# Mixture of experts: the last token tile of each sequence is taken out of the routing and run through all 16 experts

## What was changed

Tile 7 of each sequence leaves the routing. The router, its tables, the fetches and the gathers work on 14 token tiles (`NS`) in place of 16, so the number of slot tiles `NJT` goes from 79 to 71 and that of the gathers from 64 to 56. The two remaining tiles (256 tokens) have their own logits and choice inside the expert loop, and after it they go through all 16 experts (`dense_*`), each result added to `x` with its weight, which is zero for an expert that was not chosen.

The router starts when tiles 0 to 6 have left the attention. What remains of the attention for its last units (`weigh_v`, `turn_p`, `project`, `take_o`, `update`) moves to places within and behind the router's work. The transposes for the logits of tiles 0 to 3 of both sequences move into the attention loop (`gate_turn_early`). The gather buffer holds eight token tiles in place of four, and the adds of gathered rows sit in the expert loop from iteration 58 on (three token tiles) and between the experts of the dense part (nine token tiles), the last two behind it. The copy of each expert result from PSUM (`take_y`) goes from VectorE to ScalarE. The groups of two fetches and their limit of four groups ahead are as before, with the ring of rows counted on a shared semaphore.

```diff
+        TURN_AT, EARLY_TURNS = 6, 4
+
+        def outs(L, k):
+
+            return k + 1 + (min(max((k + 1) // 2 - TURN_AT + 1, 0), B * EARLY_TURNS) if L == "G" else 0)
...
-            for g in range(NG16 + 2):
+            for g in range(NG16 + 2 if L == "A" else NG16):
...
+                if L == "G" and 0 <= g - TURN_AT < 2 * EARLY_TURNS:
+                    gate_turn_early(pe, g - TURN_AT)
...
             if L == "G":
-                gate_colsum(pe)
-                gate_logits(pe, 2)
+                pe.wait_ge(s("sub_ready"), 2 * NG16 + done(L, "sub_ready"))
+                gate_turn(pe, 4)
                 gate_turn(pe, 5)
-                gate_logits(pe, 3)
+                pe.wait_ge(sem("H_in"), LOADS["H"])
+                for m in range(EARLY_TURNS):
+                    gate_logits(pe, m)
                 gate_turn(pe, 6)
+                weigh_v(2 * NG16 - 3)
+                gate_logits(pe, 4)
+                gate_logits(pe, 5)
+                gate_logits(pe, 6).then_inc(sem("H_table_ps"), 1)
+                turn_p(2 * NG16 - 2, HT)
+                project(NG16 - 2)
+                weigh_v(2 * NG16 - 2)
+                turn_p(2 * NG16 - 1, HT)
+                return weigh_v, project
...
+                exps(2 * NG16 - 1)
+                gate_copy(act, 4)
+                gate_copy(act, 5)
+                take_o(2 * NG16 - 3)
+                gate_copy(act, 6)
+                return take_pT, take_o
...
+        TB = HT - 1
+        NS = B * TB
+        SPARSE, LAST = slice(0, TB), slice(TB, HT)
+        tile_of = lambda i: i // TB * HT + i % TB
...
+        NJ = NS * P * TOP // P + NE
...
-        NFS, NBB = 4, 4
-        FIRST_T = NT // 2
-        NJT = (B * S * TOP + NE * (P - 1)) // P
+        NFS, NBB, RING = 4, 8, 16
+        FIRST_T = NS // 2
+        NJT = (NS * P * TOP + NE * (P - 1)) // P
         NJ1 = (FIRST_T * P * TOP + NE * (P - 1)) // P
         FETCH_AT = (0, *range(1, NJT, 2), NJT)
         FETCH_GROUPS = [range(a, b) for a, b in zip(FETCH_AT, FETCH_AT[1:])]
...
+        TURN7_AT, LOGITS7_AT, CHOOSE7_AT, EXP7_AT, WEIGH7_AT = 2, 4, 22, 30, 34
...
+        IN_LOOP = {58 + n: divmod(n, TOP) for n in range(3 * TOP)}
...
+        def gate_turn_early(pe, i):
+            n, b = divmod(i, B)
+            pe.wait_ge(sem("x_new"), i + 1 + done("G", "x_new"))
+            pe.wait_ge(sem("on_ready"), turned_early(i) - 1 + done("G", "on_ready"))
+            if i == 0:
+                pe.wait_ge(sem("H_in"), LOADS["H"])
+                for c in range(DC):
+                    nc.tensor.matmul(COLSUM, ones, pk["H"]["gate"][:, c * NE:(c + 1) * NE], start=c == 0, stop=c == DC - 1)
+            for c in range(DC):
+                mm = nc.tensor.transpose(ps[:, EARLY_BANK, (1 + c) * P:(2 + c) * P], x[:, n + b * HT, c * P:(c + 1) * P], ident)
+            mm.then_inc(sem("o_ps"), 1)
...
+        def moe_pe(pe, weigh_v, project):
             pe.wait_ge(sem("H_const"), 1)
             pe.wait_ge(sem("H_step"), 2)
-            ranks = ps[:, RANK_B, 0:NT * NE].rearrange("p (t e) -> p t e", t=NT)
-            nc.tensor.matmul(ranks, BEFORE16, MSEL, start=True, stop=False, skip_group_check=True)
-            nc.tensor.matmul(ranks[:, 1:, :], ONES16, MCUM[1][:, TPAD:TPAD + NT - 1, :], start=False, stop=True, skip_group_check=True)
-            nc.tensor.matmul(ps[:, COUNT_B, 0:2 * NE].rearrange("p (h e) -> p h e", h=2), ONES16,
-                             MCUM[1][:, TPAD + FIRST_T - 1:TPAD + NT:NT - FIRST_T, :], start=True,
+            nc.tensor.matmul(RANKS, BEFORE16, MSEL, start=True, stop=False, skip_group_check=True)
+            nc.tensor.matmul(RANKS[:, 1:, :], ONES16, MCUM[1][:, TPAD:TPAD + NS - 1, :], start=False, stop=True, skip_group_check=True)
+            nc.tensor.matmul(COUNTS.rearrange("p (h e) -> p h e", h=2), ONES16,
+                             MCUM[1][:, TPAD + FIRST_T - 1:TPAD + NS:NS - FIRST_T, :], start=True,
                              stop=True).then_inc(sem("H_table_ps"), 1)
-
-            for t in range(NT):
+            weigh_v(2 * NG16 - 1)
...
+            project(NG16 - 1)
...
+            def turn_last():
+                pe.wait_ge(sem("xn_ready"), NT + done("H", "xn_ready"))
+                pe.wait_ge(sem("xT_ready"), row_turn(TURN7_AT + 1) + done("H", "xT_ready"))
+                for c in range(DC):
+                    for b in range(B):
+                        mm = nc.tensor.transpose(DXT_PS[:, c, b * P:(b + 1) * P], XN7[:, b, c * P:(c + 1) * P], ident)
+                mm.then_inc(sem("xT_ps"), 1)
+
+            def logits_last():
+                pe.wait_ge(sem("xT_ready"), LAST_TURN + done("H", "xT_ready"))
+                pe.wait_ge(sem("aT_ready"), LOGITS7_AT + done("H", "aT_ready"))
+                for b in range(B):
+                    for c in range(DC):
+                        mm = nc.tensor.matmul(DLOGITS[:, b, :], MW["dxT"][:, c, b * P:(b + 1) * P],
+                                              pk["H"]["gate"][:, c * NE:(c + 1) * NE], start=c == 0, stop=c == DC - 1)
+                mm.then_inc(sem("H_table_ps"), 1)
+
+            def dense_gate_up(e):
+                if e < 2:
+                    pe.wait_ge(sem("H_act"), NJT)
+                else:
+                    pe.wait_ge(sem("H_act"), NJT + e - 1)
+                for k in range(2):
+                    for c in range(DC):
+                        mm = nc.tensor.matmul(ps[:, GU_B[e % 2], k * B * P:(k + 1) * B * P],
+                                              MB[:, e, (2 * c + k) * INTER:(2 * c + k + 1) * INTER], MW["dxT"][:, c, :],
+                                              start=c == 0, stop=c == DC - 1)
+                mm.then_inc(sem("H_gu_ps"), 1)
+
+            def dense_down(e):
+                pe.wait_ge(sem("H_act"), NJT + e + 1)
+                if e < 2:
+                    pe.wait_ge(sem("H_y"), NJT)
+                else:
+                    pe.wait_ge(sem("H_last_y"), B * (e - 1))
+                for b in range(B):
+                    mm = nc.tensor.matmul(ps[:, YT_B[e % 2], b * D:(b + 1) * D], MW["dact"][:, e % 2, b * P:(b + 1) * P],
+                                          MB[:, e, EW2:EW2 + D], start=True, stop=True)
+                mm.then_inc(sem("H_y_ps"), 1)
...
+                if j == TURN7_AT:
+                    turn_last()
+                if j == LOGITS7_AT:
+                    logits_last()
+            dense_gate_up(0)
             down(NJT - 1, at.pop(NJT - 1))
-
-        def moe_act(act):
+            for e in range(NE):
+                if e + 1 < NE:
+                    dense_gate_up(e + 1)
+                dense_down(e)
...
+            for i in range(0, 4):
+                normed(i)
+            take_pT(2 * NG16 - 2)
+            for i in range(4, 8):
+                normed(i)
+            take_o(2 * NG16 - 2)
+            for i in range(8, NS):
+                normed(i)
+            take_pT(2 * NG16 - 1)
+            take_o(2 * NG16 - 1)
...
+            norm_act(act, "H1", LAST)
...
+            def take_y(j):
+                i = j // 2
+                act.wait_ge(sem("H_y_ps"), j + 1)
+                if j % 2 == 0 and i >= 3:
+                    act.wait_ge(sem(f"H_out{i % 3}"), 16 * (i // 3))
+                nc.scalar.copy(MW["y"][:, i % 3, j % 2, :], ps[:, YT_B[j % 2], 0:D]).then_inc(sem("H_y"), 1)
+
+            def dense_squash(e):
+                act.wait_ge(sem("H_gu_ps"), NJT + e + 1)
+                if e >= 2:
+                    act.wait_ge(sem("H_act"), NJT + e - 1)
+                nc.scalar.activation(MW["dsg"][:, e % 2, :], ps[:, GU_B[e % 2], 0:B * P], ACT.Silu).then_inc(sem("H_silu"), 1)
...
+                if j:
+                    take_y(j - 1)
+                if j == TURN7_AT:
+                    act.wait_ge(sem("xT_ps"), LAST_TURN + done("H", "xT_ps"))
+                    nc.scalar.copy(MW["dxT"], DXT_PS).then_inc(sem("xT_ready"), 1)
+                if j == EXP7_AT:
+                    act.wait_ge(sem("H_step"), 9)
+                    nc.scalar.activation(MW["dpr"], MW["dpr"], ACT.Exp).then_inc(sem("p_ready"), 1)
...
+            weigh_sum(2 * NG16 - 1)
...
+            update(NG16 - 2)
+            update(NG16 - 1)
+            dve.wait_ge(sem("x_new"), NT + done("G", "x_new"))
+            norm_var_dve(dve, LAST)
+            norm_std_dve(dve, "H1", LAST)
+            for b in range(B):
+                t = TB + b * HT
+                ve.tensor_scalar(XN7[:, b, :], x[:, t, :], mean[:, t, :], rstd[:, t, :],
+                                 ALU.subtract, ALU.mult).then_inc(sem("xn_ready"), 1)
...
+            def dense_product(e):
+                dve.wait_ge(sem("H_silu"), NJT + e + 1)
+                if e >= 2:
+                    dve.wait_ge(sem("H_y_ps"), NJT + e - 1)
+                ve.tensor_tensor(MW["dact"][:, e % 2, :], MW["dsg"][:, e % 2, :], ps[:, GU_B[e % 2], B * P:2 * B * P],
+                                 ALU.mult).then_inc(sem("H_act"), 1)
+
```

(131 more changed lines are left out.)

232 lines of the change are left out of this document (118 added, 114 removed), and 14 rows, old and new, of the table TOTALS.

## The program it belongs to

```
x = x + jnp.tanh(g_xattn[3]) * _L3_xattn_ref(_layernorm(x, axis=-1), ctx_1024, ctx_1024, mask, fside, ...)
x = x + jnp.tanh(g_ffn[3]) * _L3_ffn_ref(_layernorm(x, axis=-1), gate_w, w1, w3, w2)
...
def _L3_ffn_ref(hidden_states, gate_w, w1, w3, w2):
    x = hidden_states.reshape(-1, h)                    # 2048 tokens, 256 columns
    logits = jnp.einsum('th,eh->te', x, gate_w)         # 16 experts
    probs = jax.nn.softmax(logits, axis=-1)
    topk_w, topk_idx = jax.lax.top_k(probs, 4)
    topk_w = topk_w / jnp.sum(topk_w, axis=-1, keepdims=True)
    scores = ...                                        # topk_w at its experts, 0 elsewhere
    g = jnp.einsum('th,ehi->tei', x, w1)                # 128 inner columns
    u = jnp.einsum('th,ehi->tei', x, w3)
    act = jax.nn.silu(g) * u
    expert_out = jnp.einsum('tei,eih->teh', act, w2)
    return jnp.einsum('teh,te->th', expert_out, scores)
```

## The kernel as it stood

| | us |
|---|---|
| device time, median of 3 runs | 1187.72 |
| lowest and highest run | 1183.86, 1188.93 |
| span of the profiled execution | 1185.5 |
| TensorE busy in the span | 1008.2 (85%) |
| VectorE, ScalarE, GpSimd busy | 775.9, 523.8, 458.9 |
| TensorE weight loads | 764.9 |

### One profiled run, no edit

How to read it: one execution, slowest core, us unless ns; L and a number is a source line. 1 busy time by engine, 2 the same in 40 slices (tenths; PEclk the granted TensorE clock), 3 DMA queues, 4 the chain that set the end, 5 groups by cost and what they waited for, 6 DMA issues and landing times.

```text
span 1185.5 us, 20174 instructions
## 1 busy us (share of the span) xinstructions
PE 1008.2 (85%) x7349; PEld 764.9 (65%) x7349; DVE 775.9 (65%) x2106; ACT 523.8 (44%) x1282; POOL 458.9 (39%) x436
## 2 busy tenths in 40 slices
PE   6788799996899999999999899999899839999500
PEld 5566588885446754775666788888666727888400
DVE  5999933347978877963737676345899674555533
ACT  3677433334437734862616312332676564434100
POOL 0489833400454401552000010000599506555775
PEclk9899899998899999999999999999999958999855
DMA  9500055410020000001000560000132025556743
GB/s 283 240 1 2 22 163 155 128 44 0 1 71 2 2 1 19 1 20 36 1 1 1 138 206 1 1 1 1 44 129 88 2 76 147 165 160 153 187 131 111
DMA packets 60024, 87.03 MB, mean 73 GB/s; under 512 B 21507, under 2 KB 51069, under 8 KB 57245
## 3 DMA queue, kind: packets, MB, share of 16 engines
q1 hardware_dynamic: 52493, 65.48, 17.3%
q0 software_dynamic: 7440, 20.33, 6.5%
HBM read 59.03 MB, written 26.76 MB: 72 GB/s over the span
## 4 chain that ended last, share of the span: by engine, by line
PE 50%; DVE 18%; issue 16%; POOL 11%; ACT 4%; DMA 1%; SPq 0%; POOLq 0%; DVEq 0%
PE ps L1564 5%; POOL pack_F L3164 5%; PE ps L2908 5%; PE ps L931 5%; PE ps L944 5%; PE ps L2304 4%; PE ps L2922 2%; DVE work L735 2%; PE ps L2315 2%; PE ps L2382 1%; POOL work L629 1%; PE ps L2334 1%; PE ps L2900 1%; PE ps L2348 1%; POOL work L2247 1%
## 5 line engine op out<-in xcount | busy, mean ns | idle before, releaser
L2247 POOL TENSOR_TENSOR work<-work 128x512 f32<-128x512 f32 x64 | 65.3, 1040 | 122.2 <-DVE work L2045 122.2
L3156 POOL DMA_INDIRECT dpack<-hall_rows,tile_idx x79 | 75.1, 950 | 86.0 <-DVE tile_idx L3065 39.0
L629 POOL TENSOR_TENSOR work<-work 128x624 f32<-128x624 f32 (+1 forms) x64 | 78.3, 1223 | 37.4 <-DVE work L736 36.4
L2908 PE MATMUL ps<-big,work 128*128 x316 | 83.3, 387 | 0.0
L2188 ACT ACTIVATE work<-ps,work 128x256 f32<-128x256 f32 x128 | 58.9, 475 | 26.7 <-DVE work L2040 26.7
L3164 POOL DMA_INDIRECT pack_F<-expert_rows,back_idx x64 | 62.3, 974 | 19.5 <-issue 19.5
L3069 DVE TENSOR_TENSOR work<-work,ps 128x128 f32<-128x128 f32 x79 | 22.9, 290 | 66.4 <-ACT work L2970 66.4
L536 ACT COPY work<-ps 128x640 f32<-128x640 f32 x64 | 44.3, 692 | 47.0 <-PE ps L411 46.6
L1564 PE MATMUL ps<-work,pack_F 128*128 128x256 f32 x288 | 63.4, 380 | 0.7 <-ACT work L1626 0.7
L304 POOL TENSOR_TENSOR hall<-hall,mask_add 128x1232 f32<-128x1232 f32 x16 | 41.5, 2616 | 56.5 <-DMA hall<-in_fside 56.5
L1564 PEld LDWEIGHTS ps<-work,pack_F 128*128 128x128 f32 x288 | 54.5, 190 | 8.1 <-ACT work L1626 0.9
(11 more groups left out here) (540 smaller groups left out, 2722.7 us busy)
## 6 DMA issues: line engine op xcount, KB each, us to landing
expert_rows<-work SPq DMA_DIRECT2D x39, 256.0 KB
masked_bias<-hall SPq DMA_DIRECT2D x8, 1232.0 KB, 5.2
dpack<-masked_bias SPq DMA_DIRECT2D x8, 1232.0 KB, 5.6
hall<-in_fside SPq DMA_DIRECT2D x8, 616.0 KB, 7.4
dpack<-in_pack_D SPq DMA_DIRECT2D x1, 4115.0 KB, 15.9
big<-in_w SPq DMA_DIRECT2D x4, 1024.0 KB, 11.4
big<-in_pack_B SPq DMA_DIRECT2D x1, 2052.0 KB, 10.1
pack_F<-in_pack_F SPq DMA_DIRECT2D x1, 2052.0 KB, 23.0
```

Source lines behind the costliest of these rows:

```text
L629: gp.tensor_tensor(p, p, A["rs"][:, k % 2, :].rearrange("p (h o) -> p h o", o=1).to_broadcast([P, HPC, SK[L]]), ALU.mult).then_inc(s("pn_r ...
L2247: nc.gpsimd.tensor_tensor(LW["p"][:, u, heads, :], LW["p"][:, u, heads, :], LW["rs"][:, u, heads].rearrange("p (h o) -> p h o", o=1).to_br ...
L2908: mm = nc.tensor.matmul(ps[:, GU_B[j % 2], 0:2 * INTER], MW["xT"][:, j % 2, c * P:(c + 1) * P], big[:, bass.ds(at + c * 2 * INTER, 2 * INT ...
L3156: gp.indirect_dma_start(out=fetched(j), out_offset=None, in_=hall_rows[:, :], in_offset=bass.IndirectOffsetOnAxis(ap=tile_idx[:, j:j + 1], ...
```

## Measured

Change in run time: -1.5%.

| | before | changed |
|---|---|---|
| device time, median of four runs (lowest to highest) | 1187.83 us (1183.86 to 1188.93) | 1168.78 us (1167.3 to 1170.25) |
| ratio | | 0.9845, 95% interval 0.9826 to 0.9864 |
| span of the profiled execution | 1185.5 us | 1168.2 us |

What follows compares the result with a forecast made beforehand. Three stretches in a row were taken to bound the kernel: router, expert loop on TensorE, gathers on GpSimd. Gains 10 + 13 - 2 + 10 - 3 = 28 us gave about 1160 us, range 1146 to 1174.

Steps and rivals of the forecast that it cites:

- This part of the forecast: Row of gathers on GpSimd at the end: eight fewer at 1.26 us each, 10 us gained.
- The dense part: TensorE after the expert loop: 2.6 us an expert, 42 us in all, hidden under the gathers, but only just.
- The standstill: Expert loop, iteration 58: VectorE's adds wait for the first four gathers, TensorE stands still about 8 us, off the chain.
- The fear that the clock would stay low: Dense part after the standstill: clock at 0.50, 84 us in place of 42, end near 1195 us; slower had 0.03.
- The step that failed: the router: Router ahead of the first fetch: 8 us for an earlier start, 2 us for two tiles fewer in its chain.
- A term of the sum that was mis-sized: the loop: Expert loop on TensorE: eight tiles fewer at 1.63 us give 13 us; the last pair's work gives back about 2.
- the 3 us taken off for the end: End of the kernel: adds of two tiles may follow the dense part, 3 us added to the time.
- same: Outcome class for the whole kernel's time, neither faster nor slower; given a chance of 0.02, against 0.95 for faster.

## Looking back

### Why the forecast had the direction and missed part of the size

**What made the kernel faster.** At the end of this program GpSimd issues one indirect DMA after the other, each about 1.26 us after the last, and the program ends 7.4 us (before) or 7.6 us (changed) after the last of them. Two things moved that last issue by 17.5 us, from 1178.08 to 1160.56. The row of gathers got shorter by 10.7 us (64 to 56). And it starts 6.8 us earlier, since it follows the fetches, whose pace the expert loop sets, and this loop has 71 tiles in place of 79: the stretch from the first fetch to the first gather took 115.3 us in place of 122.4. With eight gathers and their adds left out of the kernel before and nothing else changed, the last issue came 10.1 us earlier and the median fell from 1186.63 to 1178.31 us. This part of the forecast was right: 10 us had been named. The page "DMA: Bandwidth & Descriptors" of the Trainium skill (SWDGE vs HWDGE vs iDMA) says that for DMAs issued from GpSimd software there computes the descriptors; by that, GpSimd is the place of the cost, and the trace agrees: 0.95 us busy for each gather with 0.30 us between them, the same pace with VectorE waiting for them or not, and they landed about 2.8 us after their issue (median of the row), so they did not pile up in the queue behind GpSimd.

**The dense part is nearly free.** The forecast took 2.6 us an expert and 42 us in all, hidden under the gathers but only just, with 3 us added at the end. The 42 us and the overlap were right: TensorE ran the dense part from 1116.8 to 1159.7 us, 43 us. The 3 us were too many: the stretch from the last gather's issue to the end grew by 0.2 us. With the dense part left out the stretch from the first fetch to the end was 191.8 us in place of 192.8, and the median time, 1170.35 us, was no lower than the 1168.78 us with it. TensorE, idle before from 1120 us on, ran the dense part at full clock, 19.8 of 20 us busy:

```profile
1120.00:1140.00 20.00, 19.79 (x91) 16.85 (x90) 17.04 (x41) 3.07 (x8) 15.13 (x17) 1.00 0.54 159
```

This is the view by stretches of the changed kernel (length, busy us and instructions of TensorE, its weight loads, VectorE, ScalarE and GpSimd, then the granted clock, the share of the DMA engines, GB/s): the dense part on TensorE, adds on VectorE at 17.0 of 20 us, and GpSimd at 15.1, the same as when it gathered alone.

**The standstill.** The forecast said that VectorE would wait in the loop for the first gathers and that TensorE would stand still for about 8 us, off the path. It stood for 9.6 us, as VectorE's add waited for the four gathers of the first token tile, and a product that TensorE needed stood behind that add:

```profile
1097.53 0.48 DVE L3294 SCALAR_TENSOR_TENSOR x<-pack_F,work,x 128x256 f32<-128x256 f32 x1 [11.14 <-DMA pack_F<-expert_rows,back_idx]
...
1098.39 0.47 PE L2971 MATMUL ps<-pack_const,work 128*128 128x128 f32 x1 [9.58 <-DVE work L3225]
```

And it is off the path: with all adds moved behind the loop the time was 1169.97 us, not the 1159 us that a standstill on the path would have given back. The chain that the profile draws for the changed kernel goes through the standstill only because two chains end close together, and the chain view shows one. The fear that the clock would stay low did not come true: the granted clock, a mean of its levels 1.2 and 2.4 GHz as a share of the higher one, was 0.61 in the stretch of the standstill, 1090 to 1100 us, 0.94 in the next 20 us and 1.00 from there to 1160 us.

**The step that failed: the router.** The forecast gave 10 us for it, 8 for an earlier start and 2 for a shorter chain, and only 0.5 us came. Reckoned from attention unit 30, the last before the router, the router did start 7.7 us sooner (9.3 us after it in place of 17.0). But the forecast had counted what the router no longer waits for, and put at nothing what the new order puts in its way. There were two such things.

- The eight transposes that were moved into the attention loop have no price in the forecast's sum. They cost 6.0 us, 0.75 each: unit 12 to unit 30 (of 32) of the attention took 57.94 us in place of 51.94. Each of them is a round trip, TensorE's transpose and ScalarE's copy, put into two queues that the attention's own chain runs through. With the transposes placed behind the loop the stretch was 51.94 us again, the router started 3.7 us earlier, and the kernel took 1165.46 us (0.9802 of before, 0.9784 to 0.9819).
- The rest of the last attention unit stands inside the router. Its turn on TensorE is queued ahead of the router's ranks and waits for GpSimd's scaling, which waits for VectorE's row sum, which stood behind VectorE's choice of the four experts. From the router's first instruction (the maximum over the logits) to the first fetch it took 25.7 us, with two tiles fewer, where it had been 24.6. With the row sum put ahead of the choice it took 22.3 us, the 2 us below before that had been forecast, and the kernel took 1165.01 us (0.9805 of before, 0.9782 to 0.9829).

The page "PSUM — Partial Sum Buffer" of the Trainium skill (Engine vs sequencer instructions) calls the queues of ScalarE, VectorE and GpSimd strict FIFO and says that matmuls start in program order. The trace agrees: TensorE sat idle for 4.88 us ahead of a turn of the attention while the router's ranks stood behind it, and with the row sum moved the ranks went 4.7 us earlier, 1.5 us of which belong to the layers ahead.

**A term of the sum that was mis-sized: the loop.** The forecast gave 13 us for eight tiles and took 2 off for the last pair's work inside the loop. The 13 are right: without any work for the last pair the stretch from first fetch to first gather is 109.6 us, and 122.4 less 13.0 is 109.4. What comes off is 5.7 us and not 2 (5.3 against a kernel that lacks only the dense part). A turn and a set of logits that are 0.6 and 1.0 us of TensorE break the flow of a loop that works on two tiles at a time, by waits on ScalarE and VectorE: the first gate product of the loop and the eighth are 16.5 us apart (981.66 to 998.13 us) and were 12.4 us apart before (981.22 to 993.61), so 4.1 us went here; they were 12.8 us apart with the last pair's work left out. The exponential, alone among other functions of ScalarE, costs two table loads; two tiles around it took 5.15 us (1038.84 to 1043.99) in place of 3.25, so 1.9 us:

```profile
1039.04 1.28 ACT L3118 ACT_TABLE_LOAD   x1
...
1040.34 0.23 ACT L3118 ACTIVATE work<-work 128x32 f32<-128x32 f32 x1
...
1040.85 1.28 ACT L3088 ACT_TABLE_LOAD   x1
...
1042.45 0.29 DVE L3225 TENSOR_TENSOR work<-work,ps 128x128 f32<-128x128 f32 x1 [3.54 <-ACT work L3088]
```

In this timeline of the changed kernel VectorE waits 3.54 us for ScalarE once, where its usual wait in the loop is 1.14 us. The page "ScalarE: Activation LUTs" of the Trainium skill (What ACT_TABLE_LOAD costs) gives 1283 ns for a load, which this trace repeats, and about 2.66 us for a switch with its drain; the two switches here take 3.1 us together with two small instructions between them, and the measurement decides.

So the forecast's 28 us became 17.3 us of span: 9.5 us less from the router, 3.9 less from the loop, 0.7 more from the gathers, 2.8 more at the end, and 0.9 lost in layers that the change does not touch. The likeliest time of 1160 us was too low by 9 us. That it was not too low by 12 is luck, as the 3 us taken off for the end were not needed. The forecast was also surer than its sum allowed: with "faster" and "slower" counted from 2% on, a gain of 1.55% is "same", to which it had given 0.02.

### What to carry to other kernels

Work moved into a busy stage is not free because its engine has idle time there: ask for each moved piece which queue it stands in and who is behind it. Here eight pieces of 0.44 us on TensorE cost 0.75 us each. When the tail of one stage is threaded through the head of the next, put its short links (here a row sum of 0.8 us) first, where the head waits anyway. And when one engine issues a long row of DMAs at the end, count them: here their number times the price of one set the end, and 43 us of TensorE's work under them cost about 1 us.

### What the hardware showed beside this

Two tied chains hid each other: 10 us of standstill or 43 us of TensorE work could be taken away for about 1 us each in the traces (1.3 and 1.0) and for nothing that the times show, although the drawn chain ran through both. The pace of the gathers did not change with what went on beside them: first to last issue took 69.9 us for 56 in the changed kernel, 69.6 without the dense part and 69.6 without the standstill, with TensorE and VectorE busy for 19.8 and 17.0 of 20 us in the first case (1120 to 1140 us) and for 0 and 8.1 in the second.
